# A four-layer network on eight cores: the scan's gate folded into its output weight, hand-overs by tile, and a reordered last unit and last row

### What is the reference?

```python
h = _layernorm(x) * (1 + ca) + sa
x = x + ga * scan_layer(h)         # h_t = (1-g_t) h_(t-1) + g_t x_t, then Wout, bout
h = _layernorm(x) * (1 + cb) + sb
x = x + gb * chosen_ffn(h)         # one of 64 columns in each of 8 groups, by argmax of mask logits
...
h = _layernorm(x) * (1 + ca) + sa
x = x + ga * attention(h)          # 16 heads of 64, rotary positions, causal
h = _layernorm(x) * (1 + cb) + sb
P = jnp.einsum('bsd,dr->bsr', h, U1)                     # rank 32
H = jax.nn.gelu(jnp.einsum('bsr,rf->bsf', P, V1) + b1)   # 512 wide
Q = jnp.einsum('bsf,fr->bsr', H, U2)
x = x + gb * (jnp.einsum('bsr,rd->bsd', Q, V2) + b2)
```

### Which lines change?

- SCAN: the gate multiplies `woutT` and `bout` on GpSimd (`woutT_gated`, `bout_gated`), so that VectorE adds the projection straight from PSUM instead of multiplying by the gate first and adding after.
- Normalised tiles are handed to TensorE one by one. CHOOSE's modulation of row 0 is split by tile over VectorE and ScalarE.
- GELU: `uv1` is gone. `reduce_up` brings `hT` down to rank 32 with U1 repeated four times, so that the 32 rows stand in four groups of partitions; the result is copied to `hu`, and `up` multiplies each group by its quarter of V1. The GELUs of a row wait for all four products.
- Last unit: its second head is copied from PSUM by VectorE, the projection of unit 13 comes after its transposes, and `reduce_up(0)` stands ahead of the last two weightings.
- End: row 0's down products are no longer split around row 1's transposes; row 1's two tiles are added and stored separately, in two PSUM banks and over two DMA queues.

```diff
...
 SCAN_Y = (4, 3)
-DOWN_Y = (6, 5)
+DOWN_Y = ((6, 6), (5, 7))
+HU_BANKS = (1, 4)
 AHEAD = 4
...
         woT = sb("woT", [P, PAIRS, D])
-        u1T = sb("u1T", [RANK, D])
-        v1 = sb("v1", [RANK, F])
+        u1 = sb("u1", [P, FC * RANK])
+        v1 = sb("v1", [FC * RANK, P])
+        hu = sb("hu", [FC * RANK, ROWS, T])
         u2T = sb("u2T", [RANK, F])
...
         b1 = sb("b1", [P, FC])
-        uv1 = sb("uv1", [P, F])
         uv2 = sb("uv2", [P, FC, D])
...
                     i = r * NT + j
-                    last = dve.tensor_scalar(xn[:, r, j, :], x[:, i, :], mean_var[:, n, i, 0:1],
-                                             rstd[:, n, i:i + 1], ALU.subtract, ALU.mult)
-                last.then_inc(each["xn"][r], 1)
+                    dve.tensor_scalar(xn[:, r, j, :], x[:, i, :], mean_var[:, n, i, 0:1],
+                                      rstd[:, n, i:i + 1], ALU.subtract, ALU.mult).then_inc(each["xn"][r], 1)
...
+            def add_gated(n, r, psum):
+
+                if n == ATTEND:
+                    dve.wait_ge(y_add, UNITS)
+                else:
+                    dve.wait_ge(each["y"][r], nth("y", n))
+                    if n in BIASED:
+                        dve.wait_ge(each["biased"][r], nth("biased", n))
+                dve.tensor_tensor(row_tiles(r), row_tiles(r), psum.rearrange("p (j d) -> p j d", j=NT), ALU.add)\
+                   .then_inc(each["x"][r], 1)
+
             def next_stats(n, r):
...
             find_moments(SCAN, 1)
+            find_gate(SCAN)
             gated_input(0)
             scan(0)
-            find_gate(SCAN)
             normalise(SCAN, 1)
-            apply_gate(SCAN, 0, bank[SCAN_Y[0]][:, 0:T])
-            add_step(dve, SCAN, 0)
+            add_gated(SCAN, 0, bank[SCAN_Y[0]][:, 0:T])
             next_stats(SCAN, 0)
...
             gated_input(1)
-            modulate(CHOOSE, 0, bank[4][:, 0:T])
+            dve.wait_ge(mod_done, 4)
+            dve.wait_ge(each["xT"][0], nth("xT", CHOOSE))
+            dve.tensor_scalar(hT[:, 0, 0:P], bank[4][:, 0:P], modT[:, CHOOSE, 1, 0:1], modT[:, CHOOSE, 0, 0:1],
+                              ALU.mult, ALU.add).then_inc(each["h"][0], 1)
             scan(1)
...
                 find_hits(0, j)
-            apply_gate(SCAN, 1, bank[SCAN_Y[1]][:, 0:T])
-            add_step(dve, SCAN, 1)
+            add_gated(SCAN, 1, bank[SCAN_Y[1]][:, 0:T])
             next_stats(SCAN, 1)
...
                     modulate(GELU, 0, bank[0][:, 0:T])
+            dve.wait_ge(turned_ps, 2 * UNITS)
+            dve.tensor_copy(turned[:, (2 * UNITS - 1) % 4, :], turn_bank(UNITS - 1, 1)[:, :]).then_inc(last_turned, 1)
             scale_heads(UNITS - 2)
             scale_heads(UNITS - 1)
-
-            def add_gated(n, r, psum):
-
-                if n == ATTEND:
-                    dve.wait_ge(y_add, UNITS)
-                else:
-                    dve.wait_ge(each["y"][r], nth("y", n))
-                    dve.wait_ge(each["biased"][r], nth("biased", n))
-                dve.tensor_tensor(row_tiles(r), row_tiles(r), psum.rearrange("p (j d) -> p j d", j=NT), ALU.add)\
-                   .then_inc(each["x"][r], 1)
...
             modulate(GELU, last_row, bank[4][:, 0:T])
-            for r in range(ROWS):
-                add_gated(GELU, r, bank[DOWN_Y[r]][:, 0:T])
+            add_gated(GELU, 0, bank[DOWN_Y[0][0]][:, 0:T])
+            dve.wait_ge(L[GELU]["hu_ps"][last_row], 1)
+            dve.tensor_copy(hu[:, last_row, :], bank[HU_BANKS[last_row]][:, 0:T]).then_inc(L[GELU]["hu"][last_row], 1)
+            dve.wait_ge(each["biased"][last_row], nth("biased", GELU))
+            for j in range(NT):
+                i = last_row * NT + j
+                dve.wait_ge(each["y"][last_row], nth("y", GELU) + j)
+                dve.tensor_tensor(x[:, i, :], x[:, i, :], bank[DOWN_Y[last_row][j]][:, j * P:(j + 1) * P], ALU.add)\
+                   .then_inc(each["x"][last_row], 1)
...
             gate_sign_of(SCAN)
-            find_rstd(SCAN, 1)
+            pool.wait_ge(gate_done, SCAN + 1)
+            pool.wait_ge(s_scan_b, 16)
+            pool.tensor_tensor(bout_gated[RANK_MASK:RANK_MASK + 1, :, :],
+                               bout[RANK_MASK:RANK_MASK + 1, :].unsqueeze(1).to_broadcast([1, ROWS, D]),
+                               gate[RANK_MASK:RANK_MASK + 1, SCAN, :, :], ALU.mult).then_inc(bout_gate_in, 1)
+            pool.wait_ge(s_scan_w, 16)
+            pool.wait_ge(bout_gate_in, 1)
+            for r in range(ROWS):
+                pool.tensor_tensor(woutT_gated[:, r, :], woutT[:, :], gate[:, SCAN, r, :], ALU.mult)\
+                    .then_inc(woutT_gate_in, 1)
+                if r == 0:
+                    find_rstd(SCAN, 1)
             pool.wait_ge(s_ident, 16)
...
             find_rstd(CHOOSE, 0)
-            pool.wait_ge(each["xn"][0], nth("xn", CHOOSE))
+            pool.wait_ge(each["xn"][0], NT * nth("xn", CHOOSE))
             gate_sign_of(CHOOSE)
...
                     pool.wait_ge(gate_done, GELU + 1)
-                    pool.wait_ge(uv_copied, 2)
+                    pool.wait_ge(uv_copied, 1)
                     gate_down(0)
...
             scan_gates(1)
+            act.wait_ge(mod_done, 4)
+            act.wait_ge(each["xT"][0], nth("xT", CHOOSE))
+            act.activation(hT[:, 0, P:T], bank[0][:, P:T], ACT.Identity, bias=modT[:, CHOOSE, 0, 0:1],
+                           scale=modT[:, CHOOSE, 1, 0:1]).then_inc(L[CHOOSE]["h_tile1"][0], 1)
             act.activation(unused[:, :], ident[:, 0:1], ACT.Exp)
...
             copy_gates(GELU, 4, T)
-            act.wait_ge(uv_ps, 1)
-            act.activation(uv1[:, :], bank[5][:, :], ACT.Copy).then_inc(uv_copied, 1)
             act.wait_ge(each["xT"][1], nth("xT", CHOOSE))
...
             act.activation(hm[0:RANK_MASK, :], bank[5][0:RANK_MASK, 0:T], ACT.Copy).then_inc(L[CHOOSE]["hm"][1], 1)
-            act.wait_ge(uv_ps, 2)
+            act.wait_ge(uv_ps, 1)
             act.activation(uv2[:, :, :].rearrange("p c d -> p (c d)"), bank[4][:, :], ACT.Copy).then_inc(uv_copied, 1)
...
                 turned_to_sbuf(u, 0)
-                turned_to_sbuf(u, 1)
+                if u < UNITS - 1:
+                    turned_to_sbuf(u, 1)
                 if u < UNITS - 2:
...
             def gelus(r):
+                act.wait_ge(L[GELU]["up"][r], FC)
                 for c in range(FC):
-                    act.wait_ge(L[GELU]["up"][r], c + 1)
                     act.activation(hid[:, r, c, :], up_place(c), ACT.Gelu_apprx_tanh, bias=b1[:, c:c + 1]).then_inc(L[GELU]["act"][r], 1)
...
             act.activation(unused[:, :], ident[:, 0:1], ACT.Gelu_apprx_tanh)
+            act.wait_ge(L[GELU]["hu_ps"][0], 1)
+            act.activation(hu[:, 0, :], bank[HU_BANKS[0]][:, 0:T], ACT.Copy).then_inc(L[GELU]["hu"][0], 1)
             act.wait_ge(s_rank_w, 80)
...
                 gelus(r)
+            act.wait_ge(each["x"][last_row], nth("x", GELU) + 1)
+            act.dma_start(out[:, TILES - 1, :], x[:, TILES - 1, :]).then_inc(s_out, 16)
...
             def to_d_major(n, r, places):
-                pe.wait_ge(each["xn"][r], nth("xn", n))
                 for j, place in enumerate(places):
+                    pe.wait_ge(each["xn"][r], NT * (nth("xn", n) - 1) + j + 1)
                     last = pe.transpose(place, xn[:, r, j, :], ident[:, :])
...
             def scan_bias(r):
-                pe.matmul(bank[SCAN_Y[r]][:, 0:T], ones[:, :], bout[:, :].unsqueeze(1).to_broadcast([P, NT, D]),
+                pe.matmul(bank[SCAN_Y[r]][:, 0:T], ones[:, :], bout_gated[:, r, :].unsqueeze(1).to_broadcast([P, NT, D]),
                           start=True, stop=False)
...
                 pe.wait_ge(L[SCAN]["scanned"][r], 1)
+                pe.wait_ge(woutT_gate_in, r + 1)
                 for j in range(NT):
-                    last = pe.matmul(bank[SCAN_Y[r]][:, j * P:(j + 1) * P], scanned[:, r, j * P:(j + 1) * P], woutT[:, :],
+                    last = pe.matmul(bank[SCAN_Y[r]][:, j * P:(j + 1) * P], scanned[:, r, j * P:(j + 1) * P], woutT_gated[:, r, :],
                                      start=False, stop=(j == NT - 1))
...
             def find_logits(j):
-                pe.wait_ge(each["h"][0], nth("h", CHOOSE))
+                if j == 0:
+                    pe.wait_ge(each["h"][0], nth("h", CHOOSE))
+                else:
+                    pe.wait_ge(L[CHOOSE]["h_tile1"][0], 1)
                 pe.matmul(bank[1 + j][:, :], hT[:, 0, j * P:(j + 1) * P], m12[:, :], start=False, stop=True)\
...
-            def low_rank(b, which):
-                if which == 0:
-                    last = pe.matmul(bank[b][:, :], u1T[:, :], v1[:, :], start=True, stop=True)
-                else:
-                    for c in range(FC):
-                        last = pe.matmul(bank[b][:, c * D:(c + 1) * D], u2T[:, c * P:(c + 1) * P], v2[:, :],
-                                         start=True, stop=True)
```

(95 more changed lines are left out.)

### Where does the old version spend its time?

How to read it: one execution, slowest core, us unless ns; L and a number is a source line. 1 busy time by engine, 2 the same in 40 slices (tenths; PEclk the granted TensorE clock), 3 DMA queues, 4 the chain that set the end, 5 groups by cost and what they waited for, 6 DMA issues and landing times.

```text
span 123.8 us, 2508 instructions; the slowest of 8 cores (121.7 to 123.8 us)
## 1 busy us (share of the span) xinstructions
PE 113.9 (92%) x761; PEld 83.6 (68%) x762; DVE 86.9 (70%) x348; ACT 70.3 (57%) x219; POOL 63.8 (52%) x68
## 2 busy tenths in 40 slices
PE   5998989998999699899999999999999998989891
PEld 1454666764685396676786787687678666678890
DVE  6544878656699969896778669869768796744411
ACT  3224180564135726956955865775695594995350
POOL 4234170352446983788497866498489572000400
DMA  3598999200000000000000000000000000000011
GB/s 77 95 236 151 279 351 330 105 5 0 0 0 0 3 0 5 0 0 5 0 0 5 0 0 0 5 0 3 3 0 0 5 0 0 0 0 8 0 42 42
DMA packets 3741, 5.44 MB, mean 44 GB/s; under 512 B 1134, under 2 KB 2671, under 8 KB 3728
## 3 DMA queue, kind: packets, MB, share of 16 engines
q1 hardware_dynamic: 3086, 5.02, 13.0%
q10 hardware_dynamic: 578, 0.13, 1.7%
q0 software_dynamic: 64, 0.13, 0.5%
HBM read 5.02 MB, written 0.26 MB: 43 GB/s over the span
## 4 chain that ended last, share of the span: by engine, by line
PE 73%; DVE 10%; ACT 5%; DMA 5%; issue 3%; SPq 1%; POOL 1%; DVEq 0%; ACTq 0%
PE bank L1051 10%; PE bank L1099 9%; PE bank L1067 9%; PE bank L1079 7%; PE bank L1037 6%; PE bank L1125 6%; DMA x<-in_x_dram 5%; PE bank L946 3%; PE bank L922 3%; PE bank L1084 3%; PE bank L1029 2%; PE bank L869 2%; PE bank L907 2%; PE bank L917 2%; ACT turned L776 1%
## 5 line engine op out<-in xcount | busy, mean ns | idle before, releaser
L641 POOL TENSOR_TENSOR rope_b<-rope_s,rope_tab 128x512 f32<-128x512 f32 x16 | 20.4, 1273 | 16.5 <-DVE rope_s L460 14.4
L650 POOL TENSOR_TENSOR qk<-rope_a,rope_b 128x512 f32<-128x512 f32 x15 | 19.1, 1276 | 1.2
L588 POOL TENSOR_TENSOR rstd<-var_eps,minus_half 128x2 f32<-128x2 f32 x8 | 5.9, 742 | 25.6 <-DVE var_eps L320 25.5
L776 ACT ACTIVATE turned<-bank 128x512 f32<-128x512 f32 x32 | 17.4, 595 | 2.2 <-PE bank L1084 2.0
L1051 PE MATMUL bank<-hT,w_attn 128*128 128x256 f32 x64 | 16.5, 381 | 0.0
L1067 PE MATMUL bank<-qk 64*128 64x128 f32 (+1 forms) x128 | 14.8, 350 | 1.2 <-ACT val L802 1.2
L785 ACT ACTIVATE probs<-bank,nmax 128x256 f32<-128x256 f32 x32 | 15.4, 481 | 0.0
L481 DVE CUSTOM_DVE_ANT_0 bank<-bank,causal 128x256 f32<-128x256 f32 x32 | 14.9, 466 | 0.0
L1099 PE MATMUL bank<-turned,val 128*64 128x256 f32 (+1 forms) x128 | 13.9, 338 | 0.8 <-ACT turned L776 0.8
L783 ACT ACTIVATE probs<-bank,nmax 128x128 f32<-128x128 f32 x32 | 11.8, 368 | 3.1 <-DVE nmax L481 3.1
L1099 PEld LDWEIGHTS bank<-turned,val 128*64 128x64 f32 x128 | 8.0, 136 | 8.1 <-issue 5.9
(11 more groups left out here) (119 smaller groups left out, 223.5 us busy)
## 6 DMA issues: line engine op xcount, KB each, us to landing
w_attn<-in_w_attn_dram SPq DMA_DIRECT2D x3, 512.0 KB, 6.8
wmod<-in_wmod_dram SPq DMA_DIRECT2D x4, 192.0 KB, 7.1
w<-in_w_dram SPq DMA_DIRECT2D x2, 256.0 KB, 7.7
rope_tab<-in_rope_dram SPq DMA_DIRECT2D x1, 512.0 KB, 8.0
woT<-in_woT_dram SPq DMA_DIRECT2D x1, 512.0 KB, 9.2
x<-in_x_dram SPq DMA_DIRECT2D x2, 128.0 KB, 4.3
out_dram<-x SPq DMA_DIRECT2D x2, 128.0 KB, 1.7
m_bias<-in_m_bias_dram SPq DMA_DIRECT2D x1, 130.0 KB
```

The costliest lines, as they stand in the source:

```text
L641: pool.tensor_tensor(rope_b[:, u % 2, :], rope_s[:, u % 2, :], rope_tab[:, 2:4, :].rearrange("p a t -> p (a t)"), ALU.mult)\
L650: pool.tensor_tensor(qk[:, u % QK_DEPTH, :], rope_a[:, u % 2, :], rope_b[:, u % 2, :], ALU.add)\
L776: act.activation(turned[:, h % 4, :], turn_bank(u, side)[:, :], ACT.Copy).then_inc(turned_out, 1)
```

### How fast was the old version?

| | us |
|---|---|
| median of 3 runs | 125.72 |
| lowest, highest | 125.34, 127.27 |
| the profiled execution's own time | 125.64 |
| span of its slowest core (core 4); of all cores | 123.8; 121.7 to 123.8 |
| busy: TensorE (PE) / its weight loads (PEld) | 113.9 (92%) / 83.6 (68%) |
| busy: VectorE (DVE) / ScalarE (ACT) / GpSimd (POOL) | 86.9 (70%) / 70.3 (57%) / 63.8 (52%) |
| share of the chain that ended last: PE / DVE / ACT / DMA / issue | 73% / 10% / 5% / 5% / 3% |

### Did it help?

New time over old: 1.0133, so slower.

The changed kernel took 127.21 us (median of 6 runs, 126.21 to 127.64) beside 125.53 us before (median of 6, 124.76 to 127.27): ratio 1.0133, 95% interval 1.0096 to 1.0171. It is slower by 1.3%, inside the 2% that were called no change, but clear of its uncertainty and outside the forecast range of 124.5 to 126.2 us. The profiled execution took 126.91 us, with spans of 123.0 to 125.1 us on its eight cores (before 121.7 to 123.8). In the experiments the medians are over all runs, and the ratios leave out runs in the chip's slower state: one of 143.84 us with the gaps filled, one of 127.59 with the gate undone and the gaps filled, and four of 127.1 to 127.3 of the kernel before beside the latter.

The account below looks back on a forecast made before the run. The change was taken to act at two ends, the 16 attention units only passing on the front's gain. Front -0.25, last unit +0.1, last row +0.2, end -0.4: about -0.4 us, so 125.3 us, 8 in 10 between 124.5 and 126.2.

Parts of the forecast that it names:

- front: Scan projection to CHOOSE's logits: one modulation tile per engine starts logits about 0.25 us sooner; saved gate multiply ends nothing.
- last unit: Last attention unit: VectorE's copy removes TensorE's 0.36 us wait, `reduce_up(0)` in the queue adds about 0.45; 0.1 us lost.
- last row: Row 1's final chain: reduction, copy, up products, GELUs, last down quarter and hand-overs take 4.0 us against 3.8; 0.2 lost.
- the last add and store: Kernel end: adding one tile instead of two saves 0.2 of 0.42 us, the smaller store perhaps as much; -0.4.
- The rival: Last row: four up products run one after another, row 1's GELUs start 1.3 us later, 126.6 us; no chance given.

### Why was the prediction wrong?

The forecast was 125.3 us and no change that counts; 127.21 us was measured. The main cause is the rank-32 steps of the last layer: with them undone (and with them the unsplit down products of row 0), and the rest of the change kept, the kernel took 125.02 us, 2.2 us less (1.9 by the ratios to the kernel before, 1.0133 and 0.9979). Measured with the gate's part taken out, they cost 1.24% of the time by a longer path (0.9906 to 1.003 of the time before) and another 1.26% by a lower TensorE clock (1.003 to 1.0156). With the gate's part kept, the two were not separated: products put into TensorE's gaps then left the time at 127.36 us. The scan's gate costs 0.74 us more, and without both parts what is left of the change is a gain (124.28 us).

By stages, on a typical core at full clock, forecast and measured are: front -0.25 and +0.62 us; last unit +0.1 and -0.05; row 1's transposes nothing and +0.26; last row +0.2 and +0.85; the last add and store -0.4 and -0.14.

- **The last row, the step that failed.** The forecast priced the chain from row 1's modulation to its last down product at 4.0 us against 3.8 before: reduction to rank 32 0.45, copy 0.4, up products 0.5, four GELUs 1.77, last quarter of the down products 0.45, and hand-overs. Measured is 4.69. Three terms were too small:
  - The reduction took 0.70 us, not 0.45. The smaller figure is about what such a product adds to a queue of others (row 0's, put ahead of the last weightings, cost 0.43), not the time until its result can be used.
  - The four up products took 0.71 us, not 0.5. They do run side by side, as forecast, since one full-height reduction of the same 256 columns took 0.70. The Trainium skill, "TensorEngine Tiling (Array Packing)", section Theoretical Speedup, states up to four times for 32 rows; here it is 0.71 us against 1.97 for the four full-height up products before.
  - From the start of the GELUs to the last down product it took 2.64 us, not 1.77 + 0.45 = 2.22. The down products were taken to hide behind the GELUs but for a quarter, but at 2.02 us they are slower than the four GELUs at 1.57, so they set the pace from the first GELU on.

  The copy, 0.42 us, was right, and the hand-overs were smaller than forecast (0.23 us in all, not 0.43). Before, the down products also took about 1.95 us, but only the up products stood ahead of them on the same engine, with no wait between.
- **The transposes, left out.** With row 0's down products in one piece, TensorE reaches row 1's transposes only when they end: 4.87 us from the last weighting instead of 4.51 with the products split and the rest of the change kept (4.61 in the kernel before), 0.36 us that the forecast did not name. No run splits them with the rank-32 steps kept.
- **The clock, left out.** The forecast priced the new waits as waits. They also left TensorE idle for 0.71, 0.52 and 0.69 us one after another. On one profiled core it was busy for 1.42 of 3 us there, the granted clock then fell to half, and the last down products took 3.54 us instead of 2.02. In the profiled executions the clock fell at the end on five of 16 cores with the gaps empty, and on none of 16 with products in the gaps. Since eight cores run and the slowest counts, one such core can be enough: five of the six runs of the changed kernel had at least one core with a mean clock of 0.985 or 0.986, and the one without took 126.21 us. With the gate taken out and products put into the gaps, 125.93 us; with the same gaps empty, 127.49 us (on two chips; 1.003 and 1.0156 of the kernel before beside each). The gaps are not the only place where it falls: the kernel before also had a core with a mean clock of 0.986 in five of its 14 runs beside the filled gaps, and in none of its 13 beside the empty ones. The Trainium skill, "TensorE: Matmul & The Clock Gate", section "A second HAM failure mode: psum-queue depth-cycling", tells of a kernel in which frequent short idle times between groups of matmuls made the clock switch between its two levels; the trace here shows one fall, 1.00 to 0.50, with no gap above 0.71 us in that row.
- **The front, wrong in sign.** Forecast was a gain of 0.25 us from CHOOSE's modulation on two engines, and nothing from the gate. The modulation on VectorE did shrink from 0.54 to 0.40 us, and with the gate's part and the rank-32 steps taken out the front gained 0.18 us (8.94 and 15.32 us to 8.86 and 15.22). But GpSimd, idle during row 0's scan before, now scales the bias and the weight. Beside this work the scan ran 1.02 us instead of 0.69 on four of eight cores, on three others the product ahead of it 0.98 instead of 0.42, and row 1's normalisation waited for its `rstd` behind it. With both parts undone 124.28 us were measured, with the gate's part put back 125.02: it costs 0.74 us. That the saved multiply was off the path was not tested by itself; that moved work can enter the path was not looked at.
- **The last unit, nearly right.** Row 0's reduction costs the 0.43 us that were priced (78.90 against 78.46 us to the last weighting), but the copy by VectorE and the later projection save 0.49 us (78.95 to 78.46) and not 0.36, so the stage is 0.05 us shorter, not 0.1 longer.
- **The end, too hopeful.** The add and the store together won 0.14 us of the 0.4 forecast. Of the 0.2 given to the add, about 0.08 came: the last add ended 0.37 us after the last down product, 0.45 before. The 0.2 given to the store was worked out from no row; about 0.06 is left for it.
- **The rival.** The forecast's strongest other way, the four up products one after another and 126.6 us, came closer by a mechanism that did not happen: the four took 0.71 us together.

The sums do not simply add up: the gate costs 0.74 us where the rank steps are undone, and nothing measurable where they stay (127.49 without the gate, 127.21 with it). A likely reason is that there the clock picks the slowest core; no run shows it.

### What carries over to other kernels?

Count a low-rank split by the steps that wait for each other, not by the products it saves: it turned a row's up products from 1.97 us into 0.70 and 0.71, and lengthened the path. Price a product whose result the next step waits for by its whole time (0.70 us here), not by what it adds to a queue (0.43). Where two stages are pipelined, the slower one sets the pace from the first hand-over on, and a stage that must be complete before the next begins is paid in full. On the engine with the switched clock, gaps that lengthen the path can cost as much again by the clock (1.24% and 1.26% here), and on several cores a loss that strikes a few of them is a loss in nearly every run (five of six). Work moved to an idle engine can enter the path there.

### What did the hardware show?

- Under the same gaps the clock falls on one core and not on another. In the same profiled execution the gaps of core 7 and core 4 are alike (0.71, 0.52 and 0.69 us), and only core 7 fell there. The Trainium skill, "TensorE: Matmul & The Clock Gate", section "What's actually happening", says the window in which the gate watches the engine is free-running and does not start anew with the kernel; a fall on one of two like cores would fit that, but no run here tests it.
- In the front the clock fell too with the gate in the weight: 3.51 us for the mask's bias products on core 2, which took 1.88 on core 7. With the gate in and the rank steps undone, six of ten runs had a core with a mean clock under 0.99 (where in the kernel, no trace shows); with both undone, none of four. The gate is not needed for it: with the gate out and the rank steps in, core 1 also lost its clock in front, after TensorE had waited 1.15 and 1.43 us. Whether a filler in the front would stop it was not tried.
- VectorE and GpSimd slowed each other: in these traces the instruction that started second took longer. Row 0's scan took 1.02 us beside GpSimd's scaling of the bias and the weight, and 0.69 with GpSimd idle. Row 1's scan took 0.86 us where GpSimd's gate sign had started ahead of it, and 0.68 where the scan started first; the gate sign then took 0.83 us instead of 0.41. The Trainium skill, "GPSIMD Engine Reference", section Specifications, says that GpSimd shares its SBUF interfaces with VectorE and names contention with VectorE instructions that have two SBUF inputs, which the scan is; the numbers agree with it.
- Scaling a single partition of 256 elements took GpSimd 0.72 us where VectorE did not delay it, as long as a product of 128 partitions of 256 elements (0.73); 128 partitions of 128 took 0.45. Here the elements per partition count, not the partitions.
